# Issuing half of the attention-output moves from ScalarE's queue instead of SyncE's

### What does this kernel compute?

```python
x = x + attention(layernorm(x), ctx, ctx, Wq, bq, Wk, bk, Wv, bv, Wp, bp)
    # scores = qh @ kh.T / sqrt(16), causal mask, softmax, @ vh, heads joined, @ Wp.T + bp
x = x + ffn(layernorm(x), w_fc, b_fc, w_proj, b_proj)
    # h = gelu(bq(x) @ bq(w_fc).T + b_fc);  bq(h) @ bq(w_proj).T + b_proj
    # bq: blocks of 32 along the last dimension share an exponent, mantissas of 3 bits
```

### What was edited?

The eight moves are split by destination. `move_heads(sp, 0)` on SyncE issues the four that fill `oden[0]`. `move_heads(act, 1)` on ScalarE issues the four that fill `oden[1]`: in a step, after the first four Exp and before the next four; after the last step, behind the last copy to `oT` and before the feed-forward stage. Sources, destinations, sizes and the count of `o_moved` stay as they are.

```diff
--- before.py
+++ after.py
@@ -193,6 +193,14 @@
 
             return type(i) is not int or i >= n
 
+        def move_heads(eng, n):
+
+            for g in range(4):
+                lo = 32 * g + HD * n
+                eng.dma_start(oden[n][:, :, :, 32 * g:32 * g + 32].rearrange("p c b x -> p (c b) x"),
+                              oT[lo:lo + HD, :, :, :, :].rearrange("p j b k r -> p (j b k r)"))\
+                   .then_inc(sm["o_moved"], 16)
+
         block = es.enter_context(nc.Block())
 
 
@@ -281,12 +289,7 @@
             def move_out(i):
 
                 sp.wait_ge(sm["o_copied"], 2 * i + 2)
-                for g in range(4):
-                    for n in range(2):
-                        lo = 32 * g + HD * n
-                        sp.dma_start(oden[n][:, :, :, 32 * g:32 * g + 32].rearrange("p c b x -> p (c b) x"),
-                                     oT[lo:lo + HD, :, :, :, :].rearrange("p j b k r -> p (j b k r)"))\
-                          .then_inc(sm["o_moved"], 16)
+                move_heads(sp, 0)
 
             spill(0, 0)
             gather(0, 0, 0)
@@ -422,6 +425,9 @@
                 if from_step(i, 1):
                     copy_out(i - 1, 1)
                 exps(i, 0)
+                if from_step(i, 1):
+                    act.wait_ge(sm["o_copied"], 2 * i)
+                    move_heads(act, 1)
                 exps(i, 1)
                 if ahead(i):
                     copy_proj(i + 1, 0)
@@ -453,6 +459,8 @@
 
             steps(act, step)
             copy_out(NPAIR - 1, 1)
+            act.wait_ge(sm["o_copied"], 2 * NPAIR)
+            move_heads(act, 1)
 
             def gelu(t, par):
                 for n in range(2):
```

### What does the profiler show before the change?

The page is one execution under the profiler, slowest core; times in us unless marked ns, Lnnn a source line. Parts: engine busy times, 40 slices in busy tenths (PEclk is TensorE's granted clock), DMA queues, the critical chain, the costliest instruction groups (busy, mean ns, idle before and its releaser), DMA issues.

```text
span 346.0 us, 6322 instructions
## 1 busy us (share of the span) xinstructions
PE 268.9 (78%) x2128; PEld 188.6 (55%) x2128; DVE 210.3 (61%) x419; ACT 179.9 (52%) x455; POOL 72.8 (21%) x70
## 2 busy tenths in 40 slices
PE   2721996988795996997996997795997896877763
PEld 1610774666564764765774775574674363444442
DVE  5020368826773393573674566429526999999990
ACT  2210455457365665556565644654557463676642
POOL 5000000400020011011011011001400534666654
PEclk9995599599997898999899899587559698899988
DMA  8496665485458257457448446626100400000001
GB/s 204 79 227 82 154 109 168 63 89 93 81 72 117 69 64 106 78 80 102 91 68 89 94 83 74 79 62 70 25 0 12 51 6 24 32 32 30 30 30 61
DMA packets 153846, 26.65 MB, mean 77 GB/s; under 512 B 134997, under 2 KB 153569, under 8 KB 153825
## 3 DMA queue, kind: packets, MB, share of 16 engines
q1 hardware_dynamic: 151184, 23.75, 41.9%
q10 hardware_dynamic: 2640, 2.62, 2.6%
HBM read 13.77 MB, written 8.39 MB: 64 GB/s over the span
## 4 chain that ended last, share of the span: by engine, by line
PE 36%; DVE 20%; DMA 12%; SPq 11%; ACT 11%; issue 8%; POOL 1%; DVEq 0%; ACTq 0%; POOLq 0%
SPq L287 10%; PE bank L943 9%; PE bank L954 8%; DMA oden<-oT 7%; ACT prob L386 5%; DVE h_amax L830 5%; PE bank L937 4%; DMA scratch<-full 4%; PE bank L966 3%; DVE h_exp L156 3%; PE bank L981 3%; PE bank L892 3%; PE bank L901 2%; DVE h_mag L159 2%; DVE hrn L839 2%
## 5 line engine op out<-in xcount | busy, mean ns | idle before, releaser
L386 ACT ACTIVATE prob<-bank,negm 128x128 f32<-128x128 f32 x256 | 69.3, 382 | 42.7 <-DVE negm L683 42.7
L954 PE MATMUL bank<-ident_f,prob 128*128 128x128 f32 x256 | 46.0, 319 | 29.4 <-ACT prob L386 29.2
L688 DVE COPY probT<-bank 128x512 f32<-128x512 f32 x32 | 22.1, 689 | 72.6 <-PE bank L954 72.6
L683 DVE TENSOR_REDUCE negm<-bank 128x4 f32<-128x512 f32 x64 | 41.2, 685 | 31.5 <-PE bank L943 31.4
L954 PEld LDWEIGHTS bank<-ident_f,prob 128*128 128x128 f32 x256 | 33.5, 161 | 40.9 <-ACT prob L386 38.7
L943 PEld LDWEIGHTS bank<-k_mem,q_mem 16*128 16x128 f32 x512 | 36.6, 215 | 17.7 <-issue 17.7
L943 PE MATMUL bank<-k_mem,q_mem 16*128 16x128 f32 x512 | 43.3, 315 | 0.0
L525 POOL TENSOR_TENSOR rs<-ve,neg_half 128x2 f32<-128x2 f32 x8 | 5.5, 691 | 150.9 <-DVE ve L731 150.9
L567 POOL TENSOR_TENSOR hq<-hrn,h_mag 128x1024 bf16<-128x1024 f32 x16 | 30.7, 1918 | 27.3 <-DVE hrn L839 27.3
L937 PE MATMUL bank<-mask,ident_b 128*128 128x512 bf16 x64 | 23.7, 458 | 12.3 <-DMA q_mem<-scratch 12.2
L392 ACT COPY probT<-bank 128x512 f32<-128x512 f32 x32 | 19.5, 610 | 14.2 <-PE bank L954 13.7
(11 more groups left out here) (108 smaller groups left out, 435.6 us busy)
## 6 DMA issues: line engine op xcount, KB each, us to landing
scratch<-full SPq DMA_DIRECT2D x16, 256.0 KB, 5.0
oden<-oT SPq DMA_DIRECT2D x64, 64.0 KB, 2.9
k_mem<-scratch SPq DMA_DIRECT2D x32, 64.0 KB, 2.3
q_mem<-scratch SPq DMA_DIRECT2D x32, 64.0 KB, 2.3
scratch_v<-vrow SPq DMA_DIRECT2D x16, 128.0 KB
V<-scratch_v SPq DMA_DIRECT2D x16, 128.0 KB, 3.3
out<-res SPq DMA_DIRECT2D x16, 128.0 KB, 1.7
X<-in_x ACTq DMA_DIRECT2D x1, 1536.0 KB, 8.5
```

The costliest lines, as they stand in the source:

```text
L386: ins = nc.scalar.activation(prob[:, k % 4, g, :], score_b[k % 2][:, g * P:(g + 1) * P], ACT.Exp, bias=negm[:, k % 2, g:g + 1])
L683: V.tensor_reduce(negm[:, k % 2, :], score_b[k % 2][:, :].rearrange("p (g t) -> p g t", g=4), axis=AX.X, op=ALU.max, negate=True).then_inc ...
L954: ins = T.transpose(probT_b[k % 2][:, g * P:(g + 1) * P], prob[:, k % 4, g, :], ident_f[:, :])
```

### What were the times without the change?

| | |
|---|---|
| time, median of 3 runs | 351.26 us (347.45 to 351.58) |
| the profiled execution | 347.83 us, span 346.0 us |
| mean granted TensorE clock | 0.864 |
| busy: PE, DVE, ACT, POOL | 268.9, 210.3, 179.9, 72.8 us |
| chain that ended last: SyncE's issues of `oden<-oT` | 10% of the span |
| the same chain: transfers `oden<-oT` | 7% of the span |
| issue to landing, median: `oden<-oT`, `q_mem<-scratch` | 2.9 us, 2.3 us |
| idle time of ScalarE before Exp (L386), ended by VectorE | 42.7 us of the span |

### Faster or slower?

Change in run time: +2.0%.

| | before | after |
|---|---|---|
| median | 350.25 us (10 runs) | 357.04 us (10 runs) |
| lowest, highest | 347.45, 351.61 | 355.03, 359.37 |
| ratio, 95% interval | | 1.0202 (1.0164 to 1.0241) |
| the profiled execution, its span | 347.83, 346.0 | 360.39, 358.6 |
| mean granted TensorE clock | 0.864 | 0.831 |

The change costs 2.0%: +6.8 us (interval 5.7 to 8.4). The profiled execution after the change lies above all ten timed ones and the one before close to the lowest, so their spans differ by 12.6 us; rows compared across them show where time goes, and the timed ratios say how much.

The account below looks back on a forecast made before the run. ScalarE was taken to hold up each attention step, idle before Ln until the moves land. About -2 us over seven steps and +2.7 us at the end of attention gave +0.7 us, about 352.0 us, range 345.5 to 357.5.

Parts of the forecast that it names:

- dearer moves or late K and Q in every step: Slower side, in the steps: issues on two queues become dearer, or K and Q come late, up to 1 us per step, 358 us.
- The step that missed: End of attention: four issues on ScalarE before the feed-forward work, nothing covering them, 4 x 0.67 = +2.7 us.
- The 0.67: Forecast time in us of one issue on ScalarE, in the steps and at the end of attention.
- The steps' sum: Seven attention steps: Ln 0.4 to 0.8 us earlier, most steps gaining only 0.1 to 0.3; together about -2 us.
- the forecast amount: Middle step of attention: Ln of the denominators starts 0.4 to 0.8 us earlier, at about 133.1 instead of 133.56.
- The cap by Q's transfers: In steps: K's spill 0.7 us later, Q lands at 148.8, next scores at 148.98; gain only 0.1 to 0.3 us.
- The strongest way to the other side: In steps: shorter TensorE stall, clock stays up, Q gather not reached; 1.3 us times 7, less 2.7 at end: 344.9 us.
- The rival of equal cost everywhere: All eight places: two queues at once make all moves dearer, loss spread evenly; with only the steps split, about +6 us, 356 us.

### Why was the prediction right in its structure and short in its sum?

**The structure held, the size did not.** The prediction said that the split gains little in the seven steps (-2 us) and loses at the end of attention (+2.7 us), where no work of another kind covers ScalarE's issues; it gave 352.0 us, 345.5 to 357.5. Measured were 357.04 us against 350.25, +6.8 us or 2.0% (1.64 to 2.41), inside the range near its upper edge. Whether the loss is over 2%, to which it gave a chance of 0.20, or under, 0.70, the interval leaves open. That the range held owes something to luck: its upper edge was drawn for dearer moves or late K and Q in every step, and the loss came from one place instead.

**The main cause is the end of attention.** With only the last eight moves split and everything else as before, the kernel took 356.16 us, ratio 1.0212 (1.0123 to 1.0302); with the seven steps split and the last moves undivided it took 351.77 us, ratio 1.0002 (0.9955 to 1.005). Where the moves of the steps were issued in another order, the same split at the end added 0.8%, too uncertain to be told from 2%. The four issues stand between ScalarE's last output copy and the copy that the first feed-forward matmul waits for.

**The step that missed is the price of this place.** It was put at four issues of 0.67 us, 2.7 us, and at nothing beyond them. The stretch from the last output copy to the end took 80.9 to 82.2 us in four traces with the last moves undivided and 85.8 to 88.1 in four with them divided: about 5.5 us between the means. In its parts:
- The issues: the first feed-forward copy starts 3.7 to 4.4 us late, 4.4 in the change (from the output copy to the table load 5.24 us, before 0.88). One issue on ScalarE took 0.99 us in the median while SyncE issued too. With SyncE's moves left out it took 0.65, and four at the end 3.09 us. The 0.67 is near the median of the kernel before, 0.69, where one queue issued alone; even there eight at the end took 5.97 us, 0.75 each. The Trainium skill, Perfetto Trace Analysis, section "DMA Instruction — HWDGE (DVE, Sync)", says that the descriptor generator is locked for exclusive use and that the reported time of an issue contains the wait for that lock. By that rule, issues on two queues at once queue behind each other, and the traces agree in part: 0.65 alone, 0.99 together; yet eight issued on two queues took 3.6 us at the end and eight on one took 5.97, so they also overlap.
- The rest, 0.3 to 2.2 us against the mean of the undivided traces: TensorE idled 4.6 us where it had idled 0.8, with only the last moves split, and the first feed-forward matmuls took 1.06 us for a pair instead of 0.60. Whether this clock is what costs the rest is not shown. With TensorE kept busy through the wait the pair took 0.60 and the stretch 86.0 us, but one trace with nothing added had 85.8; the timed ratios, 1.0184 with TensorE kept busy and 1.0212 without, don't tell the two apart. The last tile's matmuls took 1.9 us instead of 1.0 in three of the four divided traces, and also with TensorE kept busy at the start; what brings that about stays open.

**The steps' sum was near, their path was not.** The forecast was -2 us; nothing was measured, within 1.8 us. Ln did start earlier in the mean of seven steps, 8.6 us after the output copy against 9.1, by the forecast amount. But it wasn't passed on, and in the fourth of the eight steps Ln came later, 9.7 against 8.9. There the issues held ScalarE 4.0 us and not the forecast 2.7, TensorE then stalled 4.07 us ahead of the second transposes, and the work behind ran at half clock: the Q projection took 3.64 us where it takes 1.99 at full clock, the next maxima came late, and the Exp that had started 10.1 us after the output copy started 12.4 us after it. The prediction took Ln's start for the time of the step; in that step the second wait, Exp for the maxima, ends last. That the sum came out near nothing all the same is in part luck: with private copies of 3.7 us on ScalarE in the place of the issues, and all moves left to SyncE, the kernel took 2.7% longer (2.08 to 3.35). So holding ScalarE there has a price, and the split gives it back by a way that no run isolates.

**The cap by Q's transfers did not bind.** The prediction held that K's spill would go 0.7 us later and that Q's gather behind it would then land just before the next scores need it. In the fourth step K's spill went later still (8.6 us after the output copy, before 6.5), but the scores came later too: Q landed by 148.6 and the next scores started at 150.7. Only where the steps got short did it show: with TensorE kept busy one step waited 0.43 us for Q.

**The strongest way to the other side had the right lever.** It said that if TensorE's clock stayed up the kernel would gain, 344.9 us. The clock did not stay up by itself: TensorE's longest stall was 4.07 us in the fourth step after the change and 2.94 before. When 20 spare transposes filled it, the change took 338.71 us, ratio 0.9597 to before, and the steps 25.1 to 26.1 us at full clock instead of 27 to 31. The kernel before with the same filling was not run, so the gain belongs to split and filling together. The Trainium skill, TensorE: Matmul & The Clock Gate, section "What's actually happening", says that activity releases the throttle and idleness brings it back, with two levels, 1.2 and 2.4 GHz. The trace agrees: after a stall of 4.07 us a group of four transposes took 1.12 us, after one of 0.67 us 0.66.

**The rival of equal cost everywhere fell.** If two queues at once had made all moves dearer with effect on the end, seven of eight places would have kept the loss; they kept none. An issue on ScalarE is dearer beside SyncE's, but in the steps that is hidden or given back, and at the end it is not. The moves also land later, 3.3 us after their issue against 2.9, yet with SyncE's moves left out it was still 3.2, so that is hardly the second queue's doing.

### What carries over to other kernels?

An issue of a transfer takes time of the engine that issues it, here 0.6 to 1.6 us each, 0.65 in the median alone and 0.99 while another queue issued too: put it on a compute engine only where that engine would wait anyway, and look apart at the last iteration, where the work that covers it in the loop is missing. Before counting an earlier landing as a gain, ask what TensorE does in the time that was moved: a stall ahead of a long run of matmuls can cost twice, here once as a wait of 4.07 us and once as a Q projection of 3.64 instead of 1.99 us. Where a split leaves the loop even and hurts the end, keeping it out of the end only brings the old time back, here 351.77 against 351.96 us.

### What did the runs show of the hardware that was not expected?

- The order of eight transfers on one queue matters. Four to one tile and then four to the other, instead of in turns, made the kernel 3.5% slower (ratio 1.0225 to 1.0478), with the eight issues 6.1 to 7.0 us long instead of 5.7 to 6.7, and six of the seven steps at a mean clock of 0.83 or 0.84. Why the sorted order is slower was not tried.
- Spare work on TensorE made the kernel faster: 20 transposes, together 2.35 us, in each of seven steps of the change took it 4% under the kernel before and nearly 6% under the change. What they would do to the kernel before was not tried.
- Steps of the same code came out at 27 or 30 us: the seven steps took 198.1 us in the profiled execution of the kernel before and 204.6 in that of the kernel with only the last eight moves split, whose steps are the same, with mean clocks of 0.94 in three middle steps of the one and 0.83 in the same three of the other. The longest stall in a step doesn't say which it will be: steps with stalls of 3.22 and 4.19 us had 0.94, two with 2.99 us had 0.83.
